# The low part of one product pair made by an adding transfer inside SBUF, with all pairs split

### What is the reference?

```python
def _cin(x, Ws, bs):                       # x = e: (512, 32, 32)
    h = x
    directs = []
    for i, (W, b) in enumerate(zip(Ws, bs)):         # W0 (128, 32*32), W1 (128, 64*32), W2 (1, 64*32)
        z = jnp.einsum('bhd,bmd,ohm->bod', h, x, W.reshape(O, H, F))
        z = jax.nn.relu(z + b[None, :, None])
        if i < n_layers - 1:
            h, direct = (z[:, :O // 2, :], z[:, O // 2:, :])
        else:
            direct = z
        directs.append(direct)
    return jnp.sum(jnp.concatenate(directs, axis=1), axis=-1)

h = jnp.concatenate([z, dense_ctx], axis=1)
h = jnp.maximum(h @ W_top1 + b_top1, 0.0)
h = jnp.maximum(h @ W_top2 + b_top2, 0.0)
return h @ W_top3
```

### What does the change do?

All four half tiles of pair 0 are now split, so all four pairs are. ScalarE writes the negated rounded part of pair 0 into `part0`; TensorE takes it with negated high and low weights (`w1_neg`, made once). When these products are done, GpSimd issues a DMA that adds `raw0` (the unrounded product, 1 MB) onto `part0` within SBUF, which leaves the low part there. TensorE takes that with the high weights at the end of the chunk (`matmuls_lo0`), and the copy of the chunk's result waits for it. VectorE's subtraction of pair 0 is gone. GpSimd gathers one chunk per stage and not four at once, with the adding DMA after each. To make room, some buffers share memory (`parts16` is `round16`; first weights lie in `raw`), and the scratch for GpSimd's DMA descriptors is set to 4096.

```diff
+        raw0 = sb("raw0", [P, 2, C])
+        part0 = sb("part0", [P, 2, C], F32R)
...
-        parts16 = sb("parts16", [P, HC], F32R)
+        parts16 = round16
...
-        w1_odd = sb("w1_odd", [P, 2, O])
+        w1_neg = sb("w1_neg", [P, 2, 2, O], F32R)
...
+            def rest0(g, r):
+                c = KC * g + r
+                wait_apart(pool, s_neg0_used, c + 1)
+                pool.dma_start(part0[:].rearrange("p j n -> p (j n)"), raw0[:].rearrange("p j n -> p (j n)"),
+                               accum_op=ALU.add).then_inc(s_lo0, 16)
+            def gather_later(g, k):
+                for h in range(2):
+                    wait_apart(pool, s_gather[k][h], 8 * NBQ * g)
+                pool.tensor_copy(rows_now[:, k:k + 1, :], rows_sb[:, bass.ds(KC * g + k, 1), :]).then_inc(s_rows_now, 1)
+                wait_apart(pool, s_rows_now, KC * (g - 1) + k + 1)
+                wait_apart(pool, s_store[k % 2], 48 * ((KC // 2) * (g - 1) + k // 2 + 1))
+                gather(g, k, rows_now[:, k, :])
+            def stage(g, r):
+                if not isinstance(g, int):
+                    gather_later(g + 1, r - 2)
+                rest0(g, r)
             pool.wait_ge(s_rows, 1)
             for k in range(KC):
                 gather(0, k, rows_sb[:, k, :])
-            with pool.Fori(1, NG) as g:
...
+                if k >= 2:
+                    stage(0, k - 2)
+            with pool.Fori(0, NG - 1) as g:
+                for r in range(2, 2 + KC):
+                    stage(g, r)
+            for r in range(2, KC):
+                stage(NG - 1, r)
...
             def round_part(g, r, i):
-                n = PAIRS1 * (KC * g + r) + i
+                c = KC * g + r
+                if i == 0:
+                    act.wait_ge(s_raw0, c + 1)
+                    if not (isinstance(g, int) and g == 0 and r == 0):
+                        act.wait_ge(s_parts0_used, c)
+                    nc.scalar.activation(part0[:], raw0[:], ACT.Copy, scale=-1.0).then_inc(s_neg0, 1)
+                    return
...
             def copy_z1(g, r):
                 c = KC * g + r
-                act.wait_ge(s_parts_used, PAIRS1 * (c + 1))
+                act.wait_ge(s_parts0_used, c + 1)
...
             def layer1(g, r, i):
...
+                if i == 0:
+                    return
                 dve.wait_ge(s_part_hi, n + 1)
...
+                dve.tensor_tensor(part_lo[:, at, :, :], raw[:, at, :, :], part_hi[:, at, :, :],
+                                  ALU.subtract).then_inc(s_part_lo, 1)
...
-                if i == ODD:
-                    pe.wait_ge(s_raw, n + 1)
-                    for at in range(halves(i), 4):
-                        product(at // 2, at % 2, w1_odd[:, at // 2, :], raw, i % RAWS)
...
+            def product0(g, r, w, j, stop):
+                for half in range(2):
+                    last = pe.matmul(z1_banks(g, r)[:, half, :], w, part0[:, j, HC * half:HC * half + HC],
+                                     start=False, stop=stop)
+                return last
+            def matmuls_neg0(g, r):
+                pe.wait_ge(s_neg0, KC * g + r + 1)
+                for j in range(2):
+                    for w in range(2):
+                        last = product0(g, r, w1_neg[:, w, j, :], j, False)
+                last.then_inc(s_neg0_used, 1)
+            def matmuls_lo0(g, r):
+                pe.wait_ge(s_lo0, 16 * (KC * g + r + 1))
+                for j in range(2):
+                    last = product0(g, r, w1_hi[:, j, :], j, j == 1)
+                last.then_inc(s_parts0_used, 1)
...
-                    matmuls_parts(g, r, i)
+                    if i > 0:
+                        matmuls_parts(g, r, i)
+                    else:
+                        matmuls_neg0(g, r)
+                matmuls_lo0(g, r)
...
-    nc = bacc.Bacc("TRN2", target_bir_lowering=False, num_devices=1)
+    nc = bacc.Bacc("TRN2", target_bir_lowering=False, num_devices=1, dynamic_dma_scratch_size=4096)
```

More of the change, by code:

```diff
@@ L38 @@
 PAIRS = PAIRS0 + PAIRS1
-HALVES = (1, 4, 4, 4)
-ODD = 0
+SPLITS = PAIRS1 - 1
 XQR = 4
@@ L117, in build @@
         w0b_sb = raw[:, 0, 0, 0:SLO * O].rearrange("p (t o) -> p t o", o=O)
-        w16_sb = sb("w16_sb", [P, 2, O])
+        w16_sb = raw[:, 1, 0, 0:2 * O].rearrange("p (t o) -> p t o", o=O)
         w16_round = sb("w16_round", [P, O], F32R)
-        w16_rest = sb("w16_rest", [P, O])
-        w16_signed = sb("w16_signed", [P, 2, O])
+        w16_rest = raw[:, 1, 0, 2 * O:3 * O]
+        w16_signed = raw[:, 1, 0, 3 * O:5 * O].rearrange("p (t o) -> p t o", o=O)
         w16_parts = sb("w16_parts", [P, 2, O], F32R)
@@ L149, in build @@
         s_ps = z0b_ps[:, 0, :]
-        loads = [(w0_sb[:], w0a), (w0b_sb, w0b), (w16_sb[:], w16), (signs[:], signs_in),
+        loads = [(w0_sb[:], w0a), (w0b_sb, w0b), (w16_sb, w16), (signs[:], signs_in),
                  (bias_sb[:], bias_cin), (w1_sb[:], w1[:, 0, :, :]), (w1b_sb, w1[:, 1, :, :]),
-                 (w1_odd[:], w1[:, 1, 2 * ODD:2 * ODD + 2, :]), (w2_sb[:], w2), (b2_sb[:], b2),
+                 (w2_sb[:], w2), (b2_sb[:], b2),
                  (ones[:], ones_in), (mask[:], mask_in),
@@ L185, in build @@
         s_parts_used = sem("parts_used")
+        s_raw0 = sem("raw0_ready")
+        s_neg0 = sem("neg0_ready")
+        s_neg0_used = sem("neg0_used")
+        s_lo0 = sem("lo0_ready")
+        s_parts0_used = sem("parts0_used")
         s_p16 = sem("prod16_ready")
@@ L210, in build @@
         s_apart = sem("waits_apart")
[L212 to L218, removed]
         def pairs0(g, r, i):
@@ L475, in round_part @@
             def round_part(g, r, i):
-                n = PAIRS1 * (KC * g + r) + i
+                c = KC * g + r
[5 more added lines that the diff above has]
+                    return
+                n = SPLITS * c + i - 1
+                at = (r + i - 1) % SRING
                 act.wait_ge(s_raw, n + 1)
@@ L481, in round_part @@
                     act.wait_ge(s_parts_used, n - SRING + 1)
-                nc.scalar.activation(flat(part_hi, i % SRING, i), flat(raw, i % RAWS, i),
-                                     ACT.Copy).then_inc(s_part_hi, 1)
+                nc.scalar.activation(part_hi[:, at, :, :], raw[:, at, :, :], ACT.Copy).then_inc(s_part_hi, 1)
             def copy_z0(g, r, between):
@@ L628, in _ @@
             dve.wait_ge(s_fold, 4)
-            dve.tensor_tensor(w16_rest[:], w16_sb[:, 0, :], w16_round[:], ALU.subtract).then_inc(s_fold, 1)
-            dve.tensor_tensor(w16_signed[:], w16_round[:].unsqueeze(1).broadcast_to([P, 2, O]),
+            dve.tensor_tensor(w16_rest, w16_sb[:, 0, :], w16_round[:], ALU.subtract).then_inc(s_fold, 1)
+            dve.tensor_tensor(w16_signed, w16_round[:].unsqueeze(1).broadcast_to([P, 2, O]),
                               signs[:, 1:3].unsqueeze(2).broadcast_to([P, 2, O]), ALU.mult).then_inc(s_fold, 1)
@@ L634, in _ @@
             for j in range(2):
-                dve.scalar_tensor_tensor(w16_parts[:, j, :], w16_rest[:], signs[:, 3 + j:4 + j], w16_signed[:, j, :],
+                dve.scalar_tensor_tensor(w16_parts[:, j, :], w16_rest, signs[:, 3 + j:4 + j], w16_signed[:, j, :],
                                          ALU.mult, ALU.add).then_inc(s_fold, 1)
@@ L679, in first_layer0 @@
                 dve.tensor_tensor(w1_lo[:], w1b_sb, w1_hi[:], ALU.subtract).then_inc(s_fold1, 1)
+                dve.wait_ge(s_fold1, 2)
+                for j, w in enumerate((w1_hi, w1_lo)):
+                    dve.tensor_scalar(w1_neg[:, j, :, :], w[:, 0:2, :], -1.0, None, ALU.mult).then_inc(s_fold1, 1)
                 dve.wait_ge(s_x4[0], 16 * G4)
@@ L704, in layer1 @@
                 s = r % 2
-                n = PAIRS1 * c + i
+                n = SPLITS * c + i - 1
+                at = (r + i - 1) % SRING
                 if i == 0:
@@ L716, in layer1 @@
                 xs = xs_lo[:, s, t:t + 2, :] if t < SLO else xs_hi[:, t - SLO:t - SLO + 2, :]
-                if not isinstance(n, int) or n >= RAWS:
+                if i == 0 and not (isinstance(g, int) and c == 0):
+                    dve.wait_ge(s_parts0_used, c)
+                elif i > 0 and (not isinstance(n, int) or n >= RAWS):
                     dve.wait_ge(s_part_lo, n - RAWS + 1)
-                    if (i - RAWS) % PAIRS1 == ODD:
-                        dve.wait_ge(s_parts_used, n - RAWS + 1)
                 if isinstance(g, int) and c == 0 and i == 0:
@@ L726, in layer1 @@
                     dve.wait_ge(s_hid, 2)
-                dve.tensor_tensor(raw[:, i % RAWS, :, :], hid[:, s, 1, :].unsqueeze(1).broadcast_to([P, 2, C]),
-                                  xs, ALU.mult).then_inc(s_raw, 1)
+                dve.tensor_tensor(raw[:, at, :, :] if i else raw0[:], hid[:, s, 1, :].unsqueeze(1).broadcast_to([P, 2, C]),
+                                  xs, ALU.mult).then_inc(s_raw if i else s_raw0, 1)
                 before, next1 = after(g, r)
@@ L748, in layer1 @@
```

(23 more changed lines are left out.)

### What does the profiler show before the change?

The page is one execution under the profiler, slowest core; times in us unless marked ns, Lnnn a source line. Parts: engine busy times, 40 slices in busy tenths (PEclk is TensorE's granted clock), DMA queues, the critical chain, the costliest instruction groups (busy, mean ns, idle before and its releaser), DMA issues.

```text
span 595.1 us, 5900 instructions
## 1 busy us (share of the span) xinstructions
PE 566.0 (95%) x1760; PEld 301.7 (51%) x1760; DVE 524.7 (88%) x306; ACT 279.3 (47%) x244; POOL 235.4 (40%) x135
## 2 busy tenths in 40 slices
PE   0758999999999999999999999999999999999998
PEld 0214555555464545555464545555464545555554
DVE  1449999999999989999999989999999989999932
ACT  0052656373726446373726446373727446273323
POOL 5775888885886545180825445000000000000000
PEclk9789999999999999999999999999999999999999
DMA  7677746547282736556272736546271736304000
GB/s 216 185 256 229 246 154 223 174 138 257 67 277 77 263 116 207 183 164 227 73 260 81 258 116 220 169 158 226 78 250 72 256 110 217 144 1 141 0 1 0
DMA packets 32497, 96.56 MB, mean 162 GB/s; under 512 B 9361, under 2 KB 19281, under 8 KB 28514
## 3 DMA queue, kind: packets, MB, share of 16 engines
q1 hardware_dynamic: 24482, 89.22, 45.0%
q10 hardware_dynamic: 3904, 5.06, 2.8%
q0 software_dynamic: 4096, 2.11, 2.2%
HBM read 91.11 MB, written 5.24 MB: 162 GB/s over the span
## 4 chain that ended last, share of the span: by engine, by line
PE 87%; DMA 3%; DVE 3%; ACT 2%; issue 2%; SPq 1%; POOL 0%; DVEq 0%; ACTq 0%
PE z_ps L817 49%; PE z_ps L826 31%; DVE prod L643 1%; PE z0b_ps L817 1%; ACT hid L496 1%; DMA x_fields_first<-gathered 1%; DMA gathered<-in_table,rows_sb 1%; DMA xs_lo<-x_fields_first 1%; PE z_ps L856 1%; PE q_ps L893 1%; DVE raw L727 1%; SPq L309 1%; PE z_ps L966 1%; POOL gathered L334 0%; PE z0b_ps L904 0%
## 5 line engine op out<-in xcount | busy, mean ns | idle before, releaser
L817 PE MATMUL z_ps<-prod,w_sb 128*128 128x512 f32 x736 | 331.0, 596 | 6.8 <-DVE prod L643 6.5
L334 POOL DMA_INDIRECT gathered<-in_table,rows_now x96 | 193.5, 2015 | 103.1 <-DMA x_fields<-gathered 74.2
L817 PEld LDWEIGHTS z_ps<-prod,w_sb 128*128 128x128 f32 x736 | 138.9, 190 | 157.1 <-issue 146.0
L482 ACT ACTIVATE part_hi<-raw 128x512 fp32r<-128x512 f32 (+1 forms) x64 | 101.8, 1590 | 74.7 <-DVE raw L727 74.2
L749 DVE TENSOR_TENSOR part_lo<-raw,part_hi 128x512 fp32r<-128x512 f32 (+1 forms) x64 | 120.7, 1885 | 8.1 <-ACT part_hi L482 7.6
L496 ACT ACTIVATE hid<-z_ps,bias_sb 32x1024 f32<-32x1024 f32 (+1 forms) x90 | 99.6, 1107 | 58.6 <-PE z_ps L856 43.8
L826 PE MATMUL z_ps<-part_hi,w_hi 128*128 128x512 f32 x208 | 89.1, 503 | 0.0
L643 DVE TENSOR_TENSOR prod<-hid,xs_lo 128x2048 f32<-128x2048 f32 x32 | 73.0, 2283 | 3.2 <-ACT hid L496 3.2
L727 DVE TENSOR_TENSOR raw<-hid,xs_lo 128x2048 f32<-128x2048 f32 x32 | 73.1, 2283 | 2.2 <-ACT hid L496 2.2
L727 DVE TENSOR_TENSOR raw<-hid,xs_hi 128x2048 f32<-128x2048 f32 x32 | 73.2, 2288 | 0.1
L643 DVE TENSOR_TENSOR prod<-hid,xs_hi 128x2048 f32<-128x2048 f32 x32 | 73.1, 2284 | 0.0
(11 more groups left out here) (75 smaller groups left out, 207.2 us busy)
## 6 DMA issues: line engine op xcount, KB each, us to landing
xs_hi<-x_fields SPq DMA_DIRECT2D x60, 512.0 KB, 5.9
xs_lo<-x_fields SPq DMA_DIRECT2D x56, 512.0 KB, 6.1
x<-x_fields SPq DMA_DIRECT2D x60, 128.0 KB
x<-x_fields SPq DMA_DIRECT2D x30, 256.0 KB, 7.0
x_fields<-gathered SPq DMA_DIRECT2D x30, 128.0 KB, 6.0
xs_hi<-x_fields_first SPq DMA_DIRECT2D x8, 256.0 KB, 5.6
xs_lo<-x_fields SPq DMA_DIRECT2D x8, 256.0 KB, 4.2
xq<-x_fields SPq DMA_DIRECT2D x60, 32.0 KB, 5.3
```

Of the source, the lines that this page charges most:

```text
L334: pool.indirect_dma_start(out=gathered[:, k, i, :], out_offset=None, in_=table, in_offset=bass.IndirectOffsetOnAxis(ap=rows[:, i:i + 1], a ...
L482: nc.scalar.activation(flat(part_hi, i % SRING, i), flat(raw, i % RAWS, i), ACT.Copy).then_inc(s_part_hi, 1)
L817: last = pe.matmul(out[:, half, :], weights[j], prod[:, at, j, HC * half:HC * half + HC], start=start and j == 0, stop=stop and j == 1)
```

### What were the times without the change?

| | before |
|---|---|
| time, median of 3 runs | 596.38 us (595.76 to 597.28) |
| the profiled execution: its time, its span | 597.25 us, 595.1 us |
| PE, VectorE, ScalarE, GpSimd busy over the span | 566.0, 524.7, 279.3, 235.4 us |
| 200 to 272 us: PE, VectorE, ScalarE, GpSimd busy | 71.90, 69.26, 36.06, 33.82 us of 72.00 |
| the same window: granted TensorE clock, DMA share | 1.00, 0.56 |
| the chain that ended last: `z_ps` L817, L826 | 49%, 31% of the span |

### What was expected?

TensorE was taken as the bound, in lockstep with VectorE: 596.4 us less 9.4 gives 587.0, taken as 587.5 for small losses at the first chunks. Range 584.5 to 595.0 us; chance of faster 0.74.

### Did it help?

Run time went up by 1.4%.

The kernel became slower: 604.5 us (median of 4 runs, 604.09 to 606.83) beside 596.5 us for the kernel before in the same comparison, a ratio of 1.0141 (95% interval 1.0118 to 1.0164). 587.5 us had been forecast.

A forecast was written before the change was run, and what follows sets the result against it.

The forecast's parts named there:

- moved to the chunk's end, where they stand behind rounded products and cost no further switch: On TensorE, pair 0's four low-part products move to the chunk's end, same in number, with no added switch cost.
- the 6.82 that it started from: TensorE's time in us for a quarter-split pair; a fully split one takes 6.23, so 0.59 us less per chunk.
- both engines fall by the same amount and the lockstep can be kept: TensorE loses 9.4 us over 16 chunks, VectorE 9.6 us through its dropped quarter subtraction, so neither newly bounds the other.
- half idle: ScalarE's rounding of pair 0 grows from a quarter to a whole, but ScalarE was taken to have room.
- 8 to 14 us estimated: Adding transfer of 1 MB within SBUF, issue included, landing before its result is needed three pairs later, 18.7 us.
- The forecast rival: Adding transfer lands at 20 us, TensorE stands 1.3 us per chunk end, kernel 608 us; chance of slower overall 0.20.
- The forecast gain of 9.4 us: TensorE saves 0.59 us per chunk on pair 0, over 16 chunks.

### Why was the prediction wrong?

**The main cause.** The four low products (pair 0's low part by the high weights) were put at the end of the chunk, and everything that the next chunk needs follows that end: the next first layer on TensorE (7.4 us), ScalarE's copies and roundings (11.8), VectorE's last products (6.7), TensorE's last pair (6.6). This loop had about 0.24 us to spare in the shortest periods before, 32.8 us; the products put 0.93 us more into it, and it set the period: 33.4 us, also in the chunks that had taken 32.8 and 33.1. The same placement made VectorE wait for a buffer before the last chunk, 6.9 us more (below). With the same products moved ahead of the last pair, and nothing else changed in the work, the kernel took 588.65 us instead of 604.5, 0.9877 of the kernel before (0.9858 to 0.9897).

**The step that failed: "moved to the chunk's end, where they stand behind rounded products and cost no further switch".** The prediction counted TensorE's products and the change of type between them. That count was nearly right: pair 0 with its low products takes 6.26 us, where it took 6.75 in the same chunk before, so the gain was 0.49 us and not 0.59; the 6.82 that it started from belongs to one chunk in four. It did not ask who waits for the chunk's end. A busy engine's sum says what the period cannot fall below; it does not say that the period follows when the sum falls.

**The second step that failed: "both engines fall by the same amount and the lockstep can be kept".** VectorE did lose its subtraction, but it is on the chain only with its last three instructions, 6.7 us, and the subtraction of pair 0 is not among them; all that its loss gave the loop was ScalarE's wait of 0.20 us. ScalarE, which the prediction set aside as half idle, has 11.8 us of the loop. Changing only ScalarE's order, so that a 1.12 us copy came behind the rounding of pair 2, brought the mean period of chunks 1 to 6 from 33.54 to 32.87 us (the whole kernel then took 610.34 us, because two later chunks were held up by late gathers). Half idle is an average; in this stretch ScalarE worked without a pause. Its longer rounding of pair 0 (1.89 us, before 0.61) is not in the loop: it ends at 284.24, and ScalarE then waits 2.71 us for the first layer.

**A term that was missing: the buffer's reuse in the last chunk.** `raw0`, the unrounded product of pair 0, is one buffer, and VectorE could refill it only when the low products had been taken. In the middle of the kernel it waited 6.7 us for that in all, over 13 chunks, and this did not set the period. Before the last chunk VectorE has nothing else to do: it waited 6.14 us and TensorE 4.75 us, and TensorE's next eight passes went at a mean granted clock of 0.61 (553.70 to 559.00 us), between its levels of 1.2 and 2.4 GHz, and took 5.13 us to the next group, where they take 3.03 without the wait. With the buffer set free when the adding transfer had landed, the kernel took 597.57 us; the 6.9 us came out of the last chunk alone, and the period stayed at 33.58 us.

**What was right.** The adding transfer was sized well: 8 to 14 us estimated, 10.5 measured (longest 12.3), against 18.7 us until its result is needed. The forecast rival, a transfer that lands late, did not happen: with the transfer left out the kernel took 604.8 us. That the rival's 608 us lies near the measured time is chance. The transfer's traffic raised the DMA share from 0.51 to 0.67, and TensorE's and VectorE's busy time in the same window did not change.

**The account.** Between the changed kernel and the one with the products moved lie 15.9 us. 13 periods, each shorter by 0.61 us (33.58 to 32.97), make 7.9; the last chunk makes 6.9; the rest, 1.1, lies at the start and within the spread of the runs. The forecast gain of 9.4 us was then 7.6 (596.2 to 588.65), near the 7.8 that 16 times 0.49 us makes. Of the 17.0 us between the forecast 587.5 and the measured 604.5 the loop thus makes 7.9, the buffer 6.9 and the mis-sized pair 1.6 (16 times 0.10); 0.6 is left.

### What carries over to other kernels?

When work moves to the end of a stage, follow the chain from that end through the next stage back to itself, and read the slack where it closes (here the gap between VectorE's last product and TensorE's start, 0.24 us): it must be larger than what is moved. Here the work whose input came late belonged just before the point where the busiest engine waits for another one, and not behind it. A new single buffer is priced at the place where its writer has nothing else to do, here the last chunk, and not at the average one. The price of a step is the difference between two chunks of the same kind, read at the same place.

### What did the runs show of the hardware?

GpSimd's copy of 8 numbers per partition, twelve in the kernel since the change, ends where a VectorE instruction ends: in the changed kernel and the four experiments all 60 of them end 0.03 to 0.06 us after one. In 51 it is the instruction that was running or just starting when the copy began, and VectorE goes on behind it without a pause; nine last through one or five more and end only where VectorE pauses. One of these in the changed kernel (timelines of GpSimd and VectorE):

```profile
227.00 4.12 POOL L348 COPY rows_now<-rows_sb 128x8 int32 x1
...
228.78 2.29 DVE L668 TENSOR_TENSOR prod<-hid,xs_hi 128x2048 f32<-128x2048 f32 x1
231.90 2.29 DVE L781 TENSOR_TENSOR part_lo<-raw,part_hi 128x2048 fp32r<-128x2048 f32 x1 [0.83 <-ACT part_hi L508]
```

The copy ends at 231.12, in VectorE's pause of 0.83 us. With ScalarE's order changed that pause was gone; VectorE then ran six products and subtractions back to back, and the copy that began at 223.72 ended at 236.63, in the next pause, of 0.25 us. With the low products moved instead, the period was the same and the pause was there, and the same copy (from 223.88) took 4.10 us. Why the nine did not end with the first instruction, as the other 51 did, stays open. VectorE's instructions there read two tensors in SBUF each. The Trainium skill's page "SBUF — State Buffer" (section "Who interferes with whom") says that such a VectorE instruction contends with a GpSimd instruction that reads SBUF, through a read interface that they share; these traces agree, with copies of 0.82 to 12.96 us in the run with ScalarE's order changed. No run here took the copy away, so the cause is read from where the copies end, not tested. By that reading, the pause that the faster ScalarE removed was what had let the gathers run in time.

A pause of 4.82 us of TensorE in the same run was followed by 16 passes that took 8.98 us to the next group (279.97 to 288.95), where they take 6.47 undisturbed; the granted clock over those 9 us was 0.73.
